# Layer-1 experts: which engine makes the low parts of the first-weight chunks

### What is the reference?

```python
# 8 experts, 2048 rows of 512, two experts a row; F = 2048
dispatched = xr[dispatch_mask.reshape(-1) % S].reshape(E, C, d)
h = jax.nn.relu(jnp.einsum('ecd,edf->ecf', dispatched, w1))
expert_out = jnp.einsum('ecf,efd->ecd', h, w2)
rerouted = rerouted.at[dispatch_mask.reshape(-1)].set(expert_out.reshape(-1, d))
out = jnp.einsum('ks,ksm->sm', combine_weights, rerouted)
```

### What does the change do?

VectorE gets a new function, `lo_w1`, and calls it in the second and fourth quarter of each group, after that quarter's hidden low part. GpSimd no longer makes the first-weight low parts inside the loop; it still makes those of chunks 0 and 1 ahead of it. As the two low parts of a chunk are no longer made in one engine's order, the load of a raw chunk waits for both.

```diff
             def load_w(c, src, p):
 
+                static_wait(sp, f_wl1, c - 1)
                 static_wait(sp, f_wl2, c - 1)
                 sp.dma_start(wrw[p][:, :], wc[src]).then_inc(f_w[p], 16)
...
                 for j in added[0:1]:
                     scatter_f(e - 1, j)
-                if 2 * G + 2 < NCH:
-                    lo_w(w1c, f_wh1, f_wl1, 2 * G + 2, 0)
                 for j in added[1:2]:
                     scatter_f(e - 1, j)
                 if 2 * G + 2 < C_LATE:
                     lo_w(w2c, f_wh2, f_wl2, 2 * G + 2, 0)
                 for j in added[2:3]:
                     scatter_f(e - 1, j)
-                if 2 * G + 3 < NCH:
-                    lo_w(w1c, f_wh1, f_wl1, 2 * G + 3, 1)
                 for j in added[3:4]:
                     scatter_f(e - 1, j)
...
+            def lo_w1(c, p):
+                dve.wait_ge(f_wh1, c + 1)
+                v.tensor_tensor(w1c(wcl, p), w1c(wrw, p), w1c(wch, p).bitcast(F32), ALU.subtract).then_inc(f_wl1, 1)
+
...
                     c = 2 * G + 1 + q // 2
                     if q in (0, 2) and C_LATE <= c < NCH:
                         lo_late(c)
+                    if q in (1, 3) and c + 1 < NCH:
+                        lo_w1(c + 1, q // 2)
```

### Where does the old version spend its time?

How to read it: one execution, slowest core, us unless ns; L and a number is a source line. 1 busy time by engine, 2 the same in 40 slices (tenths; PEclk the granted TensorE clock), 3 DMA queues, 4 the chain that set the end, 5 groups by cost and what they waited for, 6 DMA issues and landing times.

```text
span 1432.4 us, 21124 instructions
## 1 busy us (share of the span) xinstructions
PE 1260.9 (88%) x6014; PEld 1015.3 (71%) x6014; DVE 659.8 (46%) x1267; ACT 573.2 (40%) x1099; POOL 775.2 (54%) x491
## 2 busy tenths in 40 slices
PE   3899289898989979559999999998999999999874
PEld 1455178787867768338998998886877878788763
DVE  4999747787698795272122112122231221312240
ACT  5664433434434454432233223344343443433431
POOL 6897636665675553154335435646656475564632
PEclk9999589999999999879999999999999999999998
DMA  7465524655736776853123413525444253352432
GB/s 265 164 218 177 171 54 122 199 150 159 210 96 204 220 221 156 240 180 100 64 88 104 118 59 117 134 89 148 132 134 119 91 151 125 116 135 88 117 97 38
DMA packets 73463, 199.51 MB, mean 139 GB/s; under 512 B 11536, under 2 KB 19728, under 8 KB 62032
## 3 DMA queue, kind: packets, MB, share of 16 engines
q1 hardware_dynamic: 55664, 156.44, 31.7%
q0 software_dynamic: 17696, 41.75, 14.8%
HBM read 248.88 MB, written 51.00 MB: 209 GB/s over the span
## 4 chain that ended last, share of the span: by engine, by line
PE 50%; POOL 15%; issue 13%; DMA 9%; DVE 7%; ACT 2%; DVEq 2%; POOLq 1%; SPq 1%; ACTq 0%
PE bank L1249 22%; PE bank L1324 21%; DMA out<-yo,idx 4%; DMA D_e<-eu_d 4%; PE bank L1044 3%; POOL D_df L688 2%; POOL A_ek L581 2%; POOL A_e L588 2%; PE bank L1169 1%; POOL wcl L722 1%; POOL A_ekv L585 1%; POOL out L661 1%; POOL A_t L598 1%; POOL D_e L693 1%; PE bank L1172 1%
## 5 line engine op out<-in xcount | busy, mean ns | idle before, releaser
L722 POOL TENSOR_TENSOR wcl<-wrw,wch 128x1024 fp32r<-128x1024 f32 x124 | 311.3, 2526 | 320.0 <-ACT wch L968 319.8
L1779 DVE SCALAR_TENSOR_TENSOR htl<-bank,hth 128x512 fp32r<-128x512 f32 (+1 forms) x256 | 130.8, 553 | 505.9 <-ACT hth L1001 505.9
L1001 ACT ACTIVATE hth<-bank 128x512 fp32r<-128x512 f32 (+1 forms) x256 | 111.7, 489 | 439.5 <-PE bank L1249 422.8
L1249 PE MATMUL bank<-XTh,wch 128*128 128x384 f32 (+2 forms) x640 | 229.0, 358 | 20.1 <-POOL wcl L722 14.0
L1249 PE MATMUL bank<-XTh,wcl 128*128 128x384 f32 (+2 forms) x640 | 224.4, 351 | 0.0
L1249 PE MATMUL bank<-XTl,wch 128*128 128x384 f32 (+2 forms) x640 | 224.1, 350 | 0.0
L1324 PE MATMUL bank<-wch,hth 128*128 128x512 f32 x488 | 192.2, 394 | 8.5 <-DVE bank L1811 4.6
L1324 PE MATMUL bank<-wch,htl 128*128 128x512 f32 x488 | 191.2, 392 | 0.0
L1324 PE MATMUL bank<-wcl,hth 128*128 128x512 f32 x488 | 190.9, 391 | 0.0
L1249 PEld LDWEIGHTS bank<-XTh,wch 128*128 128x128 f32 x640 | 122.8, 192 | 39.7 <-issue 26.0
L968 ACT ACTIVATE wch<-wrw 128x1024 fp32r<-128x1024 f32 x126 | 134.0, 1063 | 0.0
(11 more groups left out here) (253 smaller groups left out, 2133.1 us busy)
## 6 DMA issues: line engine op xcount, KB each, us to landing
rgu<-gu SPq DMA_DIRECT2D x78, 1024.0 KB
wrw<-wc SPq DMA_DIRECT2D x64, 1024.0 KB, 5.0
rdn<-dn SPq DMA_DIRECT2D x39, 1024.0 KB
A_kT<-fs_t SPq DMA_DIRECT2D x16, 256.0 KB, 3.2
sgT<-x_t SPq DMA_DIRECT2D x4, 1024.0 KB, 8.0
ek_d<-A_ek SPq DMA_DIRECT2D x16, 256.0 KB, 2.2
ekv_d<-A_ekv SPq DMA_DIRECT2D x16, 256.0 KB, 2.0
eu_d<-A_e SPq DMA_DIRECT2D x16, 256.0 KB, 2.4
```

Source lines behind the costliest of these rows:

```text
L722: g.tensor_tensor(half_of(wcl, p), half_of(wrw, p), half_of(wch, p).bitcast(F32), ALU.subtract)\
L1001: s.activation(hth[p][:, c:c + n], banks[h][:, 0:n], ACT.Relu).then_inc(f_hh, 1)
L1249: last = m.matmul(bank_[:, 0:n], w1c(w, wp)[:, k, sub * P:(sub + 1) * P], a[:, xp, k, c:c + n], start=(k == 0 and i == 0), stop=(k == KD - ...
L1779: v.scalar_tensor_tensor(htl[p][:, c:c + n], banks[h][:, 0:n], 0.0, hth[p][:, c:c + n].bitcast(F32), ALU.max, ALU.subtract).then_inc(f_hl, 1)
```

### How fast was the old version?

| What | us |
|---|---|
| Time, median of 3 runs (lowest to highest) | 1437.4 (1431.26 to 1443.79) |
| Time of the profiled execution | 1434.64 |
| Its span in the profile | 1432.4 |
| TensorE busy, matmuls | 1260.9 (88% of the span) |
| VectorE busy | 659.8 (46%) |
| ScalarE busy | 573.2 (40%) |
| GpSimd busy | 775.2 (54%) |

### What happened to the run time?

Run time went down by 1.2%.

The kernel after takes 1420.22 us (median of 4 runs, 1419.18 to 1421.57), beside 1436.57 us for the kernel before on the same chip (median of 4, 1431.26 to 1443.79). The ratio is 0.9883, with a 95% interval of 0.9839 to 0.9928: some 16 us less. The two profiled spans, 1432.4 and 1418.8 us, differ by 13.6 us.

What follows compares the result with a forecast made beforehand. The prediction took TensorE to bound layer 1, so the change could only win back its stalls. 14 us of waits plus 3 of clock minus 4 coming back made 13 us less: 1424 us, range 1413 to 1437.

Steps and rivals of the forecast that it cites:

- the 14.0 us that it waits for GpSimd's low parts at the hidden part go away: Line 1249, layer 1: TensorE's seven waits for GpSimd's first-weight low parts, 14.0 us in all, should vanish.
- About 3 us of clock: TensorE's clock falls behind the two longest stalls at line 1249; without them about 3 us more is won.
- A part comes back: Second-weight subtractions still behind GpSimd's scatter chain, plus some delay on VectorE: together 4 us of the gain lost.
- each one starts two quarters before TensorE reads it: Each moved VectorE subtraction starts when ScalarE's copy ends, two quarters before TensorE reads its result; no separate size given.
- The strongest other side: 62 subtractions at 3.48 us delay hidden low parts: 31 us against 17 saved, about 1451 us; slower by over 1%: 0.08.
- The sum, 13 us: Whole kernel: 14 us of waits plus 3 of clock minus 4 coming back, 13 us less.

### Why was the prediction right, and where it was off?

The prediction said 1424 us (1413 to 1437), faster by 13 us, with 0.42 for over 1%, 0.50 for within 1% and 0.08 for slower. The kernel after took 1420.22 us, 1.2% less than before. The outcome that the prediction held likeliest, within 1%, is not the one that the median shows, and the interval of the ratio, 0.9839 to 0.9928, leaves both open.

The main cause of the measured outcome: TensorE waited for low parts that stood behind scatter-adds in GpSimd's order, at the start of the two experts with three row tiles (the fourth and the eighth; the others have four or five), and the change took enough work out of that order. A scatter-add comes every 5.4 to 6.1 us there, as it waits for the last one's DMA, and a quarter of work (half a weight chunk) lasts 4.19 (5.44 and more in the other experts), so GpSimd falls behind. With the scatter-adds merely placed two quarters apart, and no subtraction moved, the kernel took 1420.83 us, ratio 0.9903; with only twelve of the 62 subtractions moved, those around the scatter-adds of the two experts and the last two of the kernel, it took 1422.58 us, ratio 0.9891. Some 2 us have another cause, at the very end of the eighth expert: no scatter-add stands ahead there, and VectorE's subtraction is simply shorter (1.23 us for 2.36).

Point by point:

- "TensorE is the bound, and the 14.0 us that it waits for GpSimd's low parts at the hidden part go away." Right. That wait is 0 after. It was somewhat larger than it looked: in the fourth expert 1.56 us put down to VectorE's `htl` came from GpSimd's queue too. The operation named is of the next quarter, while the second-weight subtraction that these matmuls read ended 0.77 us before they started; with the scatter-adds placed apart this wait was gone.
- "About 3 us of clock, for the two longest stalls." Close. Before, behind the longest one (TensorE idle for 3.05 us), the granted clock was 0.50 from 1002.25 to 1003.60 us, the lower level of 1.2 GHz. For the same matmuls in the profile, TensorE was busy 73.47 us in the fourth expert before and 71.36 after (granted clock 0.98 and 1.00), and 56.47 and 54.79 in the eighth (0.95 and 0.97): 3.8 us less.
- "A part comes back, together 4 us." Close in size, 4.6 us: 2.2 for second-weight subtractions behind the scatter-adds, as forecast, and 2.4 for VectorE. But the second part was put down to VectorE being held up by GpSimd, and that is the step that failed. The 2.4 us are two waits for the last two chunks of the eighth expert, where TensorE waits straight for a VectorE subtraction that is not delayed (1.22 and 1.23 us). They are what is left of a longer wait: before, GpSimd's subtractions of the same two chunks cost 2.42 + 1.85 = 4.27 us. GpSimd and TensorE before, then VectorE after:

```profile
1380.27 2.35 POOL L722 TENSOR_TENSOR wcl<-wrw,wch 128x1024 fp32r<-128x1024 f32 x1 [4.86 <-ACT wch L968]
1383.18 0.43 PE L1249 MATMUL bank<-XTh,wch 128*128 128x384 f32 x1 [2.42 <-POOL wcl L722]
1388.61 2.36 POOL L722 TENSOR_TENSOR wcl<-wrw,wch 128x1024 fp32r<-128x1024 f32 x1 [5.99 <-ACT wch L968]
1391.40 0.43 PE L1249 MATMUL bank<-XTh,wch 128*128 128x384 f32 x1 [1.85 <-POOL wcl L722]
```

```profile
1369.59 1.22 DVE L1789 TENSOR_TENSOR wcl<-wrw,wch 128x1024 fp32r<-128x1024 f32 x1 [0.20 <-ACT wch L965]
1375.85 1.23 DVE L1789 TENSOR_TENSOR wcl<-wrw,wch 128x1024 fp32r<-128x1024 f32 x1 [0.20 <-ACT wch L965]
```

  Each follows ScalarE's copy, not a scatter-add. So the step "each one starts two quarters before TensorE reads it" does not hold at the end, and neither does the reading that these waits come with the scatter-adds: with the chunk before them, the last chunks make 4.7 of the 14.0 us.
- "The strongest other side: VectorE and GpSimd slow each other, 3.48 us for each of the 62." It did not happen. The median VectorE subtraction took 1225 ns; three of the 62 overlapped one on GpSimd, and two of these ran long, 4.20 and 3.47 us. GpSimd's subtraction follows the copy of the second weights, VectorE's that of the first, one quarter apart, and they meet only where GpSimd is late. The Trainium skill ("VectorE: DVE Perf Modes", the section on the TRN2 errata) gives (N + 151) / 0.96 ns for a float32 `tensor_tensor` addition of N elements; worked out for 1024, that is an estimate of 1224 ns, and the trace agrees for this subtraction.
- The sum, 13 us, against 13.6 in the profiled spans and 16 in the medians. That it meets the spans so closely is partly luck: the seven experts measured gave 17.1 us, and 3.2 us were lost ahead of the first output copy of layer 1 in this execution, which the sum did not have. What the prediction left open is where: it named the scatter-adds, but not that only experts of three tiles fall behind them, nor that in the fourth one subtraction ahead of the gathers holds the scatter-adds up. With eight subtractions moved, only those between them, the kernel took 1429.89 us: the wait went over to the second-weight subtractions (3.4 us in one wait), with the first scatter-add still 10.57 us after the fourth expert's start instead of 7.67.

The five other experts measured give 2.1 us together with all 62 subtractions moved, 2.0 with 54 of them, and 2.2 with none moved and the scatter-adds placed apart. Moving work off GpSimd in general is worth little here.

### What carries over to other kernels?

A wait on an engine's arithmetic can be a wait on something else in that engine's order: look at what stood ahead of the late instruction, here a scatter-add that waits for the last one's DMA. Before moving work to another engine, try to place the blocking instruction where its wait has already ended; that gave nearly the whole gain here (ratio 0.9903 beside 0.9883), without the move. And take out the queue, not only the instruction that the wait names: with that one alone gone, TensorE waited for the next in line.

### What did the runs show of the hardware?

A VectorE subtraction that overlaps one on GpSimd can be held until the other has ended. In the kernel after three overlapped (4.20, 3.47 and 1.27 us, for 1.23 alone), and each time VectorE ended 1.09 us after GpSimd. The longest:

```profile
1003.35 4.20 DVE L1789 TENSOR_TENSOR wcl<-wrw,wch 128x1024 fp32r<-128x1024 f32 x1 [0.20 <-ACT wch L965]
1003.54 2.92 POOL L723 TENSOR_TENSOR wcl<-wrw,wch 128x1024 fp32r<-128x1024 f32 x1
1007.48 1.01 DVE L1776 SCALAR_TENSOR_TENSOR htl<-bank,hth 128x512 fp32r<-128x512 f32 x2
```

GpSimd ends at 1006.46 us and VectorE 1.09 us later, although its record begins first. With eight subtractions moved, one that began 0.82 us before GpSimd's record took its 1.23 us undisturbed, so not every overlap holds it. The Trainium skill ("SBUF — State Buffer", the section on two separate sides) says that whichever of the two engines starts first holds a shared pair of ports for its whole instruction, and that the other fully blocks; the length agrees, the order of the records does not. GpSimd's records after a scatter-add overlap that instruction's own (2.92 us for 2.39 elsewhere), so which of the two was really first can't be read here.
